# The first pair's x moves to ScalarE's DMA queue, w1 to SyncE's, and every queue gets a new order

**Profile.** One profiled execution on the slowest core, in us unless ns is written; L12 is line 12 of the kernel. 1 busy time (PEld: TensorE's weight loads), 2 busy tenths in 40 slices (PEclk: granted clock), 3 DMA queues, 4 the chain that ended last, 5 costly groups with the idle time before them and its releaser, 6 DMA issues.

```text
span 221.8 us, 5308 instructions; the slowest of 8 cores (220.2 to 221.8 us)
## 1 busy us (share of the span) xinstructions
PE 211.3 (95%) x1638; PEld 205.2 (93%) x1638; DVE 169.7 (77%) x531; ACT 157.7 (71%) x374; POOL 128.3 (58%) x236
## 2 busy tenths in 40 slices
PE   7899999999999999999999999999999999999960
PEld 7799979999998999999999999999999999999940
DVE  0455655798597879597888986889979779987884
ACT  2367947889897389795788827888747779877740
POOL 1111565889999759892748458482375335347063
PEclk9999999999999999999999999999999999999997
DMA  5999364101000000000000000000000100201112
GB/s 134 279 252 239 121 146 89 30 3 49 3 0 0 4 1 3 0 0 3 1 0 4 0 0 4 1 3 0 0 3 1 47 4 0 95 6 47 47 47 95
DMA packets 9406, 9.77 MB, mean 44 GB/s; under 512 B 1442, under 2 KB 8100, under 8 KB 9380
## 3 DMA queue, kind: packets, MB, share of 16 engines
q1 hardware_dynamic: 9092, 9.18, 15.2%
q10 hardware_dynamic: 288, 0.27, 0.6%
HBM read 7.35 MB, written 2.10 MB: 43 GB/s over the span
## 4 chain that ended last, share of the span: by engine, by line
PE 89%; POOL 3%; DMA 2%; issue 2%; DVE 1%; ACT 0%; POOLq 0%
PE bank L587 20%; PE bank L589 20%; PE bank L588 20%; PE bank L602 6%; PE bank L749 3%; PE bank L650 3%; PE bank L595 3%; PE bank L818 3%; PE bank L824 3%; DMA adjT<-in_adjT 2%; PE bank L708 2%; PE bank L767 1%; PE bank L625 1%; PE bank L801 1%; PE bank L734 1%
## 5 line engine op out<-in xcount | busy, mean ns | idle before, releaser
L884 ACT ACTIVATE x<-x,ln_shift,ln_rstd 128x256 f32<-128x256 f32 x48 | 26.1, 595 | 4.2 <-POOL ln_shift L1429 4.2
L1425 POOL TENSOR_TENSOR ln_rstd<-ln_var_eps,neg_half 128x2 f32<-128x2 f32 x31 | 23.7, 764 | 2.6
L1422 POOL TENSOR_SCALAR ln_var_eps<-ln_mean_var 128x2 f32<-128x2 f32 x31 | 7.9, 256 | 22.9 <-DVE ln_mean_var L1097 21.6
L956 ACT ACTIVATE h_act<-bank,hyp_b_col 128x256 f32<-128x256 f32 x32 | 13.3, 469 | 9.4 <-PE bank L589 5.8
L587 PE MATMUL bank<-w_hop_hi,x3T_hi 128*128 128x256 f32 x64 | 19.1, 299 | 0.0
L587 PE MATMUL bank<-w2c_hi,hT_hi 128*128 128x258 f32 x64 | 19.1, 298 | 0.0
L587 PE MATMUL bank<-kxT_hi,hyp_w1T_hi 128*128 128x256 f32 x64 | 18.6, 290 | 0.0
L588 PE MATMUL bank<-w2c_lo,hT_hi 128*128 128x258 f32 x64 | 18.2, 284 | 0.0
L589 PE MATMUL bank<-w2c_hi,hT_lo 128*128 128x258 f32 x64 | 18.1, 283 | 0.0
L589 PE MATMUL bank<-w_hop_hi,x3T_lo 128*128 128x256 f32 x64 | 18.0, 281 | 0.0
L588 PE MATMUL bank<-w_hop_lo,x3T_hi 128*128 128x256 f32 x64 | 18.0, 281 | 0.0
(11 more groups left out here) (191 smaller groups left out, 860.4 us busy)
## 6 DMA issues: line engine op xcount, KB each, us to landing
x_in<-in_x SPq DMA_DIRECT2D x8, 256.0 KB, 5.0
out<-y SPq DMA_DIRECT2D x7, 256.0 KB, 2.2
adjT<-in_adjT SPq DMA_DIRECT2D x8, 128.0 KB, 6.2
qkv<-in_w_hop SPq DMA_DIRECT2D x2, 384.0 KB, 8.6
x<-in_w SPq DMA_DIRECT2D x2, 256.0 KB, 6.8
h_act<-in_hyp_w1T SPq DMA_DIRECT2D x1, 512.0 KB, 7.9
y_pair<-in_hyp_w2T SPq DMA_DIRECT2D x1, 512.0 KB, 9.0
w_qkv_raw<-in_w_qkv SPq DMA_DIRECT2D x1, 384.0 KB, 9.5
```

The source lines that it names most:

```text
L884: nc.scalar.activation(buf[p][:, g, :], buf[p][:, g, :], ACT.Identity, bias=shift[n][p][:, g:g + 1], scale=rstd[n][p][:, g:g + 1]).then_in ...
L956: last = nc.scalar.activation(h_act[p][:, h, :], bank_of(f"widen{half}", p)[:, i * G * N:(i + 1) * G * N], ACT.Relu, bias=hyp_b1_col[:, h: ...
L1422: gp.tensor_scalar(var_eps[n][p][:], mean_var[n][p][:, :, 1], EPS, None, ALU.add).then_inc(averaged[n].sem, 1)
L1425: gp.tensor_tensor(rstd[n][p][:], var_eps[n][p][:], neg_half[:], ALU.pow).then_inc(rooted[n].sem, 1)
```

**Old kernel.**

| what | before |
|---|---|
| time, median of 3 runs | 223.35 us (222.92 to 223.37) |
| profiled execution: time of its slowest core, first to last instruction (span) | 221.8 us (cores: 220.2 to 221.8) |
| TensorE busy | 211.3 us, 95% |
| VectorE busy | 169.7 us, 77% |
| ScalarE busy | 157.7 us, 71% |
| GpSimd busy | 128.3 us, 58% |
| granted TensorE clock, mean of the core | 0.993 |

**Reference program.**

```python
x = _layernorm(x + _L0_gnn_ref(x, adj, ...))   # three graph convolutions: adj @ (x @ W) + b, ReLU between
x = _layernorm(x + _L1_gnn_ref(x, adj, ...))   # hypergraph convolution, widened to 512, layer norm, back to 256
x = _layernorm(x + _L2_gnn_ref(x, adj, ...))   # attention sums, softmax over nodes, times v
x = _layernorm(x + _L3_gnn_ref(x, adj, ...))   # diffusion: two hops over an edge-softmax of adj
```

**Patch.** ScalarE's queue issues pair 0's x in place of w1. w1 goes to SyncE's queue. By the new numbers it stands first there, with pair 0's adjacency second (0.73 against 1.22). The plans of all five engines get new numbers, so that the order of nearly all steps differs. On TensorE `ax` of pair 0 now stands ahead of `k`, and two of the three fills go to the end of the program. Nothing that is computed changes. Cut to the start of the plans:

```diff
 PE_PLAN = {
-    "setup_fill0": 4.50,
-    "setup_fill1": 5.70,
-    "setup_fill2": 5.80,
-    "k": (5.50, 12.42, 22.15, 33.98, 70.96, 82.17, 102.65, 108.98),
-    "ax": (5.60, 12.85, 13.72, 17.61, 35.12, 38.26, 48.30, 56.52),
-    "h1": (11.01, 15.99, 19.34, 26.47, 39.12, 43.71, 55.11, 69.56),
+    "setup_fill0": 212.40,
+    "setup_fill1": 0.60,
+    "setup_fill2": 211.74,
+    "k": (8.66, 11.72, 30.86, 41.52, 66.91, 82.46, 94.44, 104.42),
+    "ax": (7.02, 10.84, 12.11, 16.97, 32.71, 36.85, 44.10, 64.42),
+    "h1": (9.38, 14.45, 17.85, 26.34, 37.72, 42.64, 56.00, 79.75),
...
 ACT_PLAN = {
-    "setup_load_w1": 0.01,
-    "setup_load_vec_cols": 0.02,
-    "setup_w1": 4.31,
+    "setup_load_x0": 0.73,
+    "setup_load_vec_cols": 1.22,
+    "setup_w1": 6.28,
...
 DVE_PLAN = {
-    "setup_w1": 4.98,
-    "incidence": (4.88, 10.51, 15.65, 16.00, 30.30, 41.29, 77.68, 99.91),
+    "setup_w1": 8.13,
+    "incidence": (6.92, 9.78, 18.88, 24.01, 45.98, 48.08, 72.14, 87.70),
...
 POOL_PLAN = {
-    "inc_w": (6.23, 9.06, 16.52, 30.90, 39.26, 72.75, 84.49, 105.27),
-    "weight": (7.04, 9.88, 17.34, 17.60, 46.80, 66.82, 81.91, 107.77),
+    "inc_w": (7.90, 10.70, 19.80, 36.63, 64.90, 70.45, 80.67, 98.00),
+    "weight": (6.96, 8.68, 11.38, 37.28, 37.51, 44.69, 93.48, 103.78),
...
 SP_PLAN = {
-    "load_adj": (1.20, 2.20, 4.70, 5.70, 6.30, 7.31, 8.32, 10.33),
-    "load": (1.70, 3.20, 4.20, 6.80, 26.61, 27.95, 29.29, 49.01),
-    "setup_w2": 2.70,
-    "setup_hyp_w2T": 15.13,
+    "setup_w1": 0.73,
+    "load_adj": (1.22, 2.20, 3.67, 5.14, 8.08, 9.06, 10.04, 23.43),
+    "load": (None, 1.71, 3.18, 6.12, 21.96, 24.41, 32.04, 50.16),
+    "setup_w2": 2.69,
+    "setup_hyp_w2T": 4.16,
...
-                "setup_load_w1": lambda _: load_const("w1"), "setup_load_vec_cols": ...
+                "setup_load_x0": lambda _: act.dma_start(x_in[0][:], x_pairs[0]).then_inc(x_loaded.of(0), 16), "setup_load_vec_cols": ...
```

More of the change, by code:

```diff
@@ L34 @@
 PE_PLAN = {
[7 rows of a table removed]
[L42 to L47, removed]
[4 rows of a table removed]
-    "turn_q": (62.47, 72.81, 87.27, 101.02, 111.05, 125.85, 140.24, 160.17),
[7 rows of a table removed]
-    "score": (106.60, 109.41, 137.74, 145.99, 161.69, 174.32, 178.88, 187.26),
[4 rows of a table removed]
@@ L65 @@
-    "s_row": (131.93, 152.24, 165.44, 175.84, 185.64, 193.88, 197.99, 205.46),
[3 rows of a table removed]
[7 rows of a table added]
+    "deg": (16.79, 35.93, 47.90, 67.72, 85.99, 104.23, 111.44, 131.54),
+    "as2": (15.91, 24.00, 29.98, 35.05, 48.96, 63.54, 81.58, 106.55),
+    "s3": (22.54, 28.52, 33.59, 39.18, 53.49, 69.81, 92.98, 114.97),
+    "gcn": (27.79, 36.12, 41.92, 51.30, 65.30, 79.02, 104.81, 120.25),
+    "setup_w2_sums": 19.31,
+    "setup_wa": 54.94,
[4 rows of a table added]
+    "turn_q": (60.41, 72.76, 85.81, 98.13, 110.88, 124.15, 140.58, 165.46),
[7 rows of a table added]
+    "score": (105.54, 123.96, 131.35, 150.03, 157.97, 171.67, 178.07, 187.79),
[4 rows of a table added]
@@ L69 @@
+    "s_row": (140.39, 156.33, 159.24, 177.88, 185.37, 194.39, 198.34, 206.40),
[3 rows of a table added]
 }
 ACT_PLAN = {
-    "setup_load_w1": 0.01,
-    "setup_load_vec_cols": 0.02,
-    "setup_w1": 4.31,
[L74 to L87, removed]
[7 rows of a table removed]
-    "setup_w_qkv": 65.28,
[4 rows of a table removed]
-    "setup_w_s": 102.25,
-    "exp": (109.49, 113.01, 140.02, 148.56, 164.25, 175.21, 181.35, 189.59),
[4 rows of a table removed]
@@ L106 @@
-    "edge": (131.77, 153.76, 166.72, 177.68, 186.19, 194.58, 197.84, 205.25),
-    "y1": (139.53, 156.00, 159.26, 180.85, 189.09, 193.09, 202.15, 208.69),
-    "norm3": (171.21, 184.63, 187.62, 196.01, 202.64, 209.69, 211.66, None),
+    "setup_load_x0": 0.73,
+    "setup_load_vec_cols": 1.22,
+    "setup_w1": 6.28,
+    "ax_hi": (8.00, 12.35, 16.17, 24.01, 34.79, 39.44, 47.94, 67.61),
+    "setup_w2": 9.62,
+    "k": (9.28, 12.84, 33.52, 47.17, 68.60, 83.08, 99.83, 107.17),
+    "h1": (10.73, 16.66, 19.84, 28.05, 40.44, 44.49, 57.96, 83.37),
@@ new lines @@
+    "setup_w3": 15.22,
+    "s2": (14.64, 23.26, 26.55, 33.03, 47.45, 56.94, 80.31, 100.12),
+    "h2": (18.14, 25.08, 31.06, 36.13, 50.04, 65.21, 84.84, 111.23),
+    "adjT_hi": (10.15, 19.54, 35.29, 43.39, 43.69, 56.64, 76.86, 80.01),
+    "s3": (24.51, 32.53, 39.94, 43.99, 60.42, 71.46, 94.63, 116.64),
+    "setup_hyp_w1T": 27.04,
+    "setup_w2_rows": 23.75,
+    "norm0": (33.81, 42.40, 59.43, 72.69, 87.05, 96.05, 117.14, 134.75),
+    "setup_hops": 37.60,
+    "kx_hi": (41.91, 53.66, 67.11, 77.16, 92.26, 110.74, 120.95, 138.73),
[7 rows of a table added]
@@ L109 @@
+    "setup_w_qkv": 54.69,
[4 rows of a table added]
+    "setup_w_s": 105.55,
+    "exp": (109.29, 126.91, 133.70, 152.58, 158.83, 173.59, 180.55, 189.07),
[4 rows of a table added]
+    "edge": (140.50, 156.34, 162.50, 177.55, 185.13, 193.90, 199.50, 205.63),
+    "y1": (137.78, 155.56, 171.03, 180.06, 188.24, 196.76, 201.89, 209.06),
+    "norm3": (166.51, 187.26, 192.13, 195.78, 202.38, 207.79, 213.00, None),
 }
 DVE_PLAN = {
-    "setup_w1": 4.98,
-    "incidence": (4.88, 10.51, 15.65, 16.00, 30.30, 41.29, 77.68, 99.91),
-    "edge_inv": (4.93, 10.56, 16.28, 22.77, 39.01, 52.77, 84.24, 100.31),
@@ L114 @@
[L114 to L122, removed]
@@ L123 @@
-    "setup_vectors": 22.12,
[4 rows of a table removed]
[L128 to L135, removed]
@@ L136 @@
-    "q_red": (64.39, 73.72, 87.69, 102.68, 112.88, 126.27, 140.66, 160.59),
[6 rows of a table removed]
-    "scored": (100.39, 108.76, 133.98, 143.91, 158.10, 173.44, 177.57, 185.94),
-    "max": (107.77, 112.55, 138.19, 147.42, 163.79, 174.75, 179.30, 188.29),
-    "prob_inv": (110.58, 117.67, 141.20, 150.51, 165.33, 177.09, 183.68, 190.67),
-    "setup_w_s_lo": 110.66,
-    "prob": (111.79, 125.84, 141.57, 150.92, 166.19, 178.00, 185.86, 191.14),
[5 rows of a table removed]
-    "sums": (137.63, 158.53, 171.81, 181.57, 190.75, 197.75, 202.89, 209.18),
@@ L154 @@
-    "sums_inv": (140.36, 159.17, 172.45, 182.69, 191.39, 198.93, 203.17, 209.80),
[12 rows of a table removed]
+    "setup_w1": 8.13,
+    "incidence": (6.92, 9.78, 18.88, 24.01, 45.98, 48.08, 72.14, 87.70),
+    "edge_inv": (7.59, 10.46, 19.56, 25.52, 55.31, 65.36, 72.82, 92.62),
+    "ax_lo": (8.74, 12.98, 16.80, 24.91, 35.43, 41.18, 48.65, 68.45),
+    "setup_w2": 11.16,
+    "h1_lo": (11.77, 18.27, 23.40, 30.30, 43.35, 47.30, 62.13, 86.76),
+    "deg_floor": (9.70, 20.29, 33.96, 52.26, 69.66, 94.17, 104.24, 110.97),
+    "deg_rec": (13.59, 27.30, 43.96, 55.23, 76.82, 100.57, 107.92, 117.88),
@@ new lines @@
+    "degree": (13.78, 33.89, 45.90, 60.68, 80.26, 101.20, 108.11, 120.53),
+    "setup_w3": 17.41,
+    "h2_lo": (19.68, 26.69, 32.67, 37.74, 51.65, 67.06, 88.26, 113.46),
+    "kscale": (24.58, 39.73, 54.90, 68.12, 87.37, 106.34, 118.40, 132.95),
+    "setup_vectors": 10.53,
[4 rows of a table added]
+    "setup_w_s": 62.82,
+    "setup_w2c": 41.79,
+    "kx_lo": (44.64, 54.29, 69.74, 80.50, 92.89, 111.96, 122.22, 139.36),
+    "hT_lo0": (55.38, 65.44, 76.20, 89.61, 102.62, 118.73, 132.01, 147.40),
+    "hT_lo1": (55.99, 66.45, 78.33, 92.01, 107.31, 119.69, 135.87, 159.48),
@@ new lines @@
+    "q_add": (58.10, 70.35, 82.00, 96.19, 109.17, 121.09, 137.91, 162.75),
+    "neg_m0": (60.60, 72.71, 86.00, 101.72, 112.56, 124.16, 140.63, 167.42),
+    "neg_m1": (62.75, 72.95, 88.87, 101.89, 113.31, 126.37, 142.45, 167.50),
+    "q_red": (60.81, 73.16, 86.21, 100.65, 112.64, 125.82, 142.53, 165.86),
[6 rows of a table added]
+    "scored": (101.27, 117.96, 127.80, 145.29, 156.08, 169.85, 176.81, 186.72),
+    "max": (108.84, 124.83, 132.62, 152.13, 158.38, 172.07, 178.47, 188.62),
+    "prob_inv": (111.22, 127.73, 134.51, 153.74, 162.67, 175.59, 182.15, 192.41),
@@ L167 @@
+    "setup_w_s_lo": 120.47,
+    "prob": (113.39, 128.72, 134.89, 155.68, 166.74, 176.74, 184.44, 192.89),
[5 rows of a table added]
+    "sums": (148.73, 160.09, 171.47, 181.57, 189.73, 198.16, 203.32, 209.50),
+    "sums_inv": (149.33, 160.66, 171.74, 182.07, 190.21, 198.81, 204.08, 210.10),
[12 rows of a table added]
 }
 POOL_PLAN = {
-    "inc_w": (6.23, 9.06, 16.52, 30.90, 39.26, 72.75, 84.49, 105.27),
-    "weight": (7.04, 9.88, 17.34, 17.60, 46.80, 66.82, 81.91, 107.77),
-    "adjT_lo": (24.40, 30.09, 40.07, 43.23, 57.98, 58.80, 93.84, 96.00),
@@ L172 @@
-    "x_b3": (25.22, 26.57, 27.91, 47.63, 52.30, 71.41, 94.66, 120.74),
-    "root0": (35.05, 40.89, 53.65, 59.62, 82.17, 86.98, 108.03, 128.71),
-    "setup_hyp_w1T": 36.72,
-    "xx": (44.05, 49.49, 61.30, 91.09, 117.93, 130.38, 144.06, 159.60),
-    "setup_w2c": 55.32,
-    "root_h": (65.09, 74.90, 89.35, 103.54, 114.52, 126.97, 142.32, 166.51),
-    "setup_hops": 67.08,
-    "root1": (78.36, 85.30, 106.09, 111.96, 134.41, 138.35, 156.19, 174.20),
-    "setup_w_qkv": 80.03,
-    "setup_bk": 96.82,
@@ L182 @@
-    "root2": (116.26, 140.03, 146.81, 157.93, 168.44, 180.66, 189.66, 197.60),
```

(55 more changed lines are left out.)

**Outcome.** The kernel now needs 1.9% more time.

The changed kernel took 227.56 us (median of 4 runs, 227.12 to 228.20), and the kernel before 223.36 us beside it: a ratio of 1.0186, with an interval of 1.0154 to 1.0218. That is 4.2 us slower. Some executions of any kernel are slow, with a lower granted clock on some cores; the times and ratios here leave them out.

The account below looks back on a forecast made before the run. The prediction took TensorE to bound the kernel: 223.35 us, less 1.2 us in the head, plus 0.25 us for new waits in the body, gives 222.4 us, with a range of 221.4 to 223.6 us.

Parts of the forecast that it names:

- TensorE bounds the kernel: Between 100 and 140 us TensorE is busy 40.00 of 40 us; the chain of waits is 89% TensorE.
- the head: Before the first product with w1, at 10.64 us: the only place for a gain, with that product 1.2 us sooner.
- the give-back: In TensorE's body: 0.25 us taken back from the gain for waits that new orders bring.
- The term of 1.2 us: Before the first product with w1: adjacency at 7.1 us, `k` at 8.95, that product at about 9.45, 1.2 us sooner.
- the adjacency, not x, would decide the start of `ax`: At pair 0's loads: x there near 5.7 us, adjacency at about 7.1, and `ax` starts 1.4 us sooner.
- the two fills ahead of the first product with w1: On TensorE before that product: both fills go, but they stood in waiting time; no gain of their own was counted.
- The way to a slower time: Adjacency at 8.3 us, no head gain, TensorE starved 0.7 us in its body: 224.05 us; slower by over 0.2%: 0.19.

**Why the prediction was wrong.**

It said that TensorE bounds the kernel, that a gain could come from the head alone (what lies before the first product with w1), 1.2 us, and that new orders would give 0.25 us of it back, for 222.4 us. The kernel took 227.56 us. The step that failed is the size of the give-back: 0.25 us was allowed, with no row behind it, for waits in the body, and the body, from the first product with w1 to the last hop, became 4.7 us longer (204.2 to 208.9 us).

- **The main cause.** The new orders put long GpSimd operations beside VectorE operations that TensorE soon needs, with little left to cover it. A product with weights needs the low part of its operand, which VectorE makes. The centring of the second hypergraph weight on VectorE took 3.71 us where it had taken 1.77, and held up the low part of h1 behind it, for a wait of TensorE of 1.25 us; two low parts of 0.7 us took 1.78 and 1.77 us beside GpSimd's splits of the hop weights, for waits of 0.84 and 1.01 us. These three are 3.1 us, on every core; a wait of 0.5 us that the body had before is gone. With the new head alone the kernel took 222.93 us, beside 223.52 for the kernel before, and with the new orders but the old head 228.63, so it is the orders behind the head, not the head and its loads, that cost the time. With only two of GpSimd's steps moved away (a sum later, the hop splits earlier) the kernel took 225.46 us, 2.1 of the 4.2 us back: the centring was back to about 1.7 us and the low parts around 70 us to 0.7.
- **VectorE as a whole was hardly slower.** The low parts of hT took 0.83 us in the mean before and 0.85 after, those of h2 1.02 and 0.83, those of h1 0.69 and 0.82. The old order had its long ones where TensorE did not come to wait; in the new one it came to wait for them.
- **The head was right in kind and too large.** The adjacency, second on its queue, landed at 7.45 us (7.1 was said), `k` (the hyperedge product) started at 9.27 (8.95) and the first product with w1 at 9.74 (9.45), from 10.64. The term of 1.2 us was 0.9 us on the profiled slowest cores and 0.4 in the median of the cores. Alone the new head brought 0.6 to 0.7 us. The 10.64 us was the head of one core, whose adjacency landed at 5.93 us; on the seven others it landed at 4.4 to 5.1, and the median start was 9.39. That the adjacency, not x, would decide the start of `ax` (adjacency times x) was right on the slowest core of the changed kernel, by little: x was there at about 7.05 us, and not near 5.7. And the two fills ahead of the first product with w1 did not stand in waiting time alone: from the start of `ax` to that product it took 2.15 to 2.22 us before, and 1.63 to 1.64 us without them on the two cores of the changed kernel where `k` did not hold it up.
- **TensorE bounds the kernel: right, and what misled.** The prediction sized the new waits by the old body, in which TensorE was busy for 40.00 of 40 us and waited almost nowhere. But that showed one good order, not that any order would do. Nor do the busy times tell the orders apart (VectorE 169.7 to 170.6 us, GpSimd 128.3 to 128.9). What counted was whether each low part was ready, and each PSUM bank read, when TensorE came to it.
- **The way to a slower time** was named: a late adjacency, at 8.3 us, and 0.7 us of starving in the body, for 224.05 us. The starving came with the adjacency at 7.45 us, and over six times as long.
- **What stays open.** The three waits less the one that is gone are 2.6 of the body's 4.7 us. Of the other 2.1, some lies in shorter waits: 0.35 us at 146 us on all cores, and one or two of 0.26 to 0.72 us between 11 and 34 us on every core; the rest is spread over gaps of under 0.2 us. After the two moves on GpSimd the body is still 3.3 us longer than before (207.55 against 204.2), and waits moved to other places. No run isolated this rest.

**What to carry to other kernels.**

When an order is made anew, the gain in one spot is the small term: go through the body for each operand that the bounding engine needs next, and ask what stands ahead of it in its producer's queue and how long that takes there, with its neighbours on other engines. An estimate of an operation by its duration alone fails where two engines slow each other: the plan left 1.56 us between the centring and the step behind it (41.79 to 43.35), about what the centring takes without a neighbour, and it took 3.71. A mend that swaps two steps of the late engine can make it worse: with the low part of h1 put ahead of the centring the kernel took 230.23 us. Moving the neighbour away showed the cause, though a part of what it gave back went into a new wait further on, as VectorE then met another of GpSimd's steps.

**What the runs showed of the hardware.**

VectorE operations with two inputs in SBUF became up to two and a half times as long beside GpSimd: the low parts of hT and h2 took 0.7 us or 1.77, and the centring's four operations 1.66 us or 4.18. The low parts that read one input from a PSUM bank were not affected: `s_lo` and `kxT_lo` took 0.68 and 0.67 us in the mean of the changed kernel, `hT_lo` and `h2T_lo` of the same size 0.85 and 0.83. The Trainium skill's page "SBUF — State Buffer", in "Who interferes with whom", says that "A DVE instruction with two SBUF inputs contends with a GpSimd instruction that reads SBUF". The traces agree, by the numbers above, and GpSimd pays as well: the split of 256 columns took 1.08 us beside the low parts and 0.74 without them.

In the rows of this case that stand closest together, the operation that starts second gets long. In the changed kernel a low part of hT started at 69.30 us, 0.04 us behind a split of 512 columns, and took 1.78 us. In the kernel before, one started at 70.22 us, 0.11 us ahead of a split of 256 columns, and took 0.70; there the split took 1.09.

A load's place on its queue counted for more than its size. In the changed kernel the 256 KB of w1, first on SyncE's queue, were there at 4.47 us, and the 128 KB of the first adjacency behind them at 7.45; before, as the first of its queue, the adjacency was there at 5.93. These are the slowest cores. In the median of the eight the adjacency went from 4.54 to 6.29 us, and the cores differ widely (4.43 to 5.93 and 4.60 to 7.73).
